# A two-layer graph network on one core: next nodes, table rows and output made inside the edge loop, and twelve gather slots

### Which function is being tuned?

```python
# x: (3125, 128) f32; src, dst: (50000,) i32, dst sorted and quadratically dense at low nodes; edge: (50000, 64)
def cgconv(x, src, dst, edge, Wf, bf, Ws, bs, gamma, beta, rmean, rvar):
    z = concatenate([x[dst], x[src], edge], axis=-1)
    msg = sigmoid(z @ Wf + bf) * softplus(z @ Ws + bs)
    summed = segment_sum(msg, dst, n)
    cnt = segment_sum(ones, dst, n)
    out = summed / maximum(cnt, 1.0)[:, None]
    out = (out - rmean) * rsqrt(rvar + 1e-5) * gamma + beta
    return out + x

h = maximum(layernorm(x), 0.0)
h = cgconv(h, ..., layer 1)
h = cgconv(h, ..., layer 2)
return x + h
```

### Which lines change?

The nodes stay in one transposed array (`nodes_t`, feature by node). Each of the first 23 chunks is a unit, the last two together are one more. `DUE` lists, from the expected density of targets, the quad with which a chunk is complete; the kernel falls to its general path where the data says otherwise. A few quads after that, TensorE turns the counts into a column, VectorE inverts it, TensorE spreads it over the partitions, and VectorE makes the next nodes in two steps (`settle`). In layer 1 the unit's rows of both second tables follow and are stored, in layer 2 its output rows. Each layer has its own tables. There are twelve gather slots (six of one-hots), indices are read straight from `src_i`, and the loops of all engines are written out.

```diff
-SL = 6
+SL = 12
+HS = 6
+def due(c):
+    return math.ceil(N_EDGES / QE * math.sqrt(P * (c + 1) / N_NODES) + MARGIN) - 1
+SINGLE = sum(due(c) <= QUADS - 3 for c in range(CH))
+UNITS = SINGLE + 1
+DUE = [due(k) for k in range(SINGLE)]
+BEHIND = 11
...
# GpSimd
-                        nc.gpsimd.tensor_copy(idx[:, v // ES, :], src_i[:, bass.ds((t2 * SL + v) * TQ, ES * TQ)])\
-                            .then_inc(idx_set, 1)
+                    for n in range(QUADS):
+                        m = n + l * QUADS
...
+                        if m >= SL:
+                            pool.wait_ge(z_ready, m - SL + 1)
+                        for k in range(tiles(m)):
+                            t = n * TQ + k
                             nc.gpsimd.indirect_dma_start(
-                                gath[:, u, k, :], None, b_table,
-                                bass.IndirectOffsetOnAxis(ap=idx[:, u // ES, u % ES * TQ + k:u % ES * TQ + k + 1],
-                                                          axis=0)).then_inc(gath_in[u], 16)
+                                gath(m % SL)[:, k, :], None, b_tables[l],
+                                bass.IndirectOffsetOnAxis(ap=src_i[:, t:t + 1], axis=0)).then_inc(gath_in[m % SL], 16)
...
# TensorE
-                for c in range(2 * CH):
-                    nc.tensor.matmul(bank[c % TP][:, 0:Z], (acc[:, 0] if l else h_t)[:, c * P:(c + 1) * P], ...)
-                    fold(0)
+            def column(k):
+                for j, c in enumerate(chunks(k)):
+                    mm = nc.tensor.matmul(small(k)[:, j:j + 1], acc[:, 1, c * P:(c + 1) * P], ident[:, 0:1], ...)
+            def spread(l, k):
+                for j, c in enumerate(chunks(k)):
+                    mm = nc.tensor.matmul(small(k)[:, j * P:(j + 1) * P], inv[:, c:c + 1].to_broadcast((P, P)), ident[:], ...)
+            def product(k, to):
+                nc.tensor.matmul(to[:, 0:2 * Z], nodes_t[:, k * P:(k + 1) * P],
+                                 w_node[:, 1].rearrange("p s j f -> p (s j f)"), start=True, stop=False)
+                nc.tensor.matmul(to[:, 0:Z], ones_row[:], bias[0:1, 1].rearrange("p j f -> p (j f)"), ...)
+            def fold(k):
+                nc.tensor.matmul(to, nodes_t[:, k * P:(k + 1) * P], ident[:], start=True, stop=False)
+                nc.tensor.matmul(to, ident[:], x_rows[:, k, :], ...)
+                    for n in range(QUADS):
+                        z_products(n)
+                        if n >= 2:
+                            sums(n - 2)
+                        if l == 0:
+                            if n - 5 in DUE:
+                                product(DUE.index(n - 5), ps_n)
+                            if n - 3 in DUE:
+                                column(k)
+                            if n - 4 in DUE:
+                                spread(0, DUE.index(n - 4))
+                        else:
+                            if n - 4 in DUE:
+                                fold(DUE.index(n - 4))
+                            if n - 3 in DUE:
+                                spread(1, DUE.index(n - 3))
...
# VectorE
-                    for s, rows_ready in ((1, b_rows), (0, a_rows)):
-                        for c in range(CH):
-                            nc.vector.scalar_tensor_tensor(ahead[:, c, s, :], bank[c % TP][:, 0:Z], inv[:, c:c + 1],
-                                                           ahead[:, c, s, :], ALU.mult, ALU.add)
+            def invert(k):
+                nc.vector.tensor_scalar(edges_col[:, at], small(k)[:, 0:len(chunks(k))], 1.0, None, ALU.max)
+                nc.vector.reciprocal(inv[:, at], edges_col[:, at]).then_inc(inv_ready, 1)
+            def settle(l, k):
+                nc.vector.scalar_tensor_tensor(acc[:, 0, at], acc[:, 0, at], bn_scale[:, l:l + 1],
+                                               small(k)[:, 0:at.stop - at.start], ALU.mult, ALU.mult)
+                nc.vector.scalar_tensor_tensor(nodes_t[:, at], acc[:, 0, at], bn_shift[:, l:l + 1],
+                                               nodes_t[:, at], ALU.add, ALU.add).then_inc(nodes_ready, 1)
...
# SyncE
+            def store_next(k):
+                for s, table in ((1, b_tables[1]), (0, a_tables[1])):
+                    sp.dma_start(table[k * P:(k + 1) * P, :], stage[:, k % NS, s, :]).then_inc(staged_out[k % NS], 16)
+            def store_out(k):
+                sp.dma_start(out[k * P:(k + 1) * P, :], x_rows[:, k, :]).then_inc(out_sent, 16)
+                        if n - BEHIND in DUE:
+                            store(DUE.index(n - BEHIND))
```

More of the change, by code:

```diff
@@ L26 @@
+import math
 from contextlib import ExitStack
@@ L178, in build, with chunks, cols, small @@
         turn_bank = [ps_s[0], ps_s[1], ps_t]
-        ahead_bank = [ps_n, ps_t]
         bank = [ps_z[i][:, 2 * j:2 * j + 2, :].rearrange("p t z -> p (t z)") for i in range(2) for j in range(2)]
         bank.append(ps_n[:, :])
+        last_rows = z[:, 0].rearrange("p (c s) z -> p c s z", s=2)
+        pair = range(SINGLE, CH)
+        def chunks(k):
+            return range(k, k + 1) if k < SINGLE else pair
+        def cols(k):
+            return slice(chunks(k).start * P, chunks(k).stop * P)
+        def small(k):
+            return ps_n if k < SINGLE - 1 else bank[0] if k < SINGLE else bank[1]
+        def tiles(m):
+            return TQ - (TILES - FULL) if m % QUADS == QUADS - 1 else TQ
+        def groups(m):
+            return [range(g * TG, min(g * TG + TG, tiles(m))) for g in range(GQ)]
         x_in = [sem(f"x_in{g}") for g in range(NG)]
@@ L248, in build @@
         g_acc = sem("g_acc")
-        edges_done = sem("edges_done")
-        out_ready = sem("out_ready")
+        counts_mm = sem("counts_mm")
+        half_mm = sem("half_mm")
+        column_mm = sem("column_mm")
+        inv_part = sem("inv_part")
+        inv_ready = sem("inv_ready")
+        spread_mm = sem("spread_mm")
+        node_part = sem("node_part")
+        nodes_ready = sem("nodes_ready")
+        next_mm = sem("next_mm")
+        next_rows = sem("next_rows")
+        staged_out = [sem(f"staged_out{i}") for i in range(NS)]
+        pair_mm = sem("pair_mm")
+        pair_b_rows = sem("pair_b_rows")
+        pair_a_rows = sem("pair_a_rows")
+        b_pair_out = sem("b_pair_out")
+        a_pair_out = sem("a_pair_out")
+        fold_mm = sem("fold_mm")
+        out_rows = sem("out_rows")
+        pair_fold_mm = sem("pair_fold_mm")
+        pair_out_rows = sem("pair_out_rows")
         out_sent = sem("out_sent")
@@ L255, in build, with gathered, loads, added @@
         IDX_LOADS, W_LOADS = 3 * 16, 4 * 16
+        IOTAS = 5 + SINGLE + 1
         ACT_GROUPS = 3
         DVE_GROUPS = NG - ACT_GROUPS
[L258 to L287, removed]
+        def gathered(m):
+            return 16 * sum(tiles(q) for q in range(m % SL, m + 1, SL))
+        def loads(m, each=1):
+            return 16 * each * (m // ES + 1)
+        def added(m, g):
+            return GQ * m + g + 1 + (GQ if m >= QUADS - 1 else 0)
+        def staged(k):
+            return 32 * (k // NS)
         def first_then_rest(eng, body, n):
@@ L345, in _ @@
             sp.dma_start(src_i[:], src_cols).then_inc(idx_in, 16)
[L347 to L361, removed]
-            for l in range(2):
[L364 to L392, removed]
-                def fast():
-                    steps(sp, load, 0, 0)
@@ new lines, in edges @@
+            def edges(m):
+                at = (m % QUADS) * QE
+                sp.dma_start(left[W:P, m % ES, :], edge_t[:, at:at + QE]).then_inc(edge_in[m % ES], 16)
+            for m in range(ES):
+                targets(sp, m)
+                edges(m)
+            def store_next(k):
+                sp.wait_ge(next_rows, k + 1)
+                for s, table in ((1, b_tables[1]), (0, a_tables[1])):
+                    sp.dma_start(table[k * P:(k + 1) * P, :], stage[:, k % NS, s, :]).then_inc(staged_out[k % NS], 16)
@@ new lines, in _ @@
+            for l in range(2):
+                store = store_out if l else store_next
+                def fast():
+                    for n in range(QUADS):
+                        m = n + l * QUADS
+                        if n >= ES:
+                            sp.wait_ge(z_mm, m - ES + 1)
+                            edges(m)
+                        rows = [first_row(sp, n * GQ + k) for k in range(GQ)]
+                        if n == 0 and l == 0:
+                            sp.wait_ge(a_out, 16 * len(STORES))
+                        for k in range(GQ):
+                            sp.dma_start(right[0:W, m % ES, k, :], a_tables[l][bass.ds(rows[k], W), :])\
+                                .then_inc(win_in[m % ES], 16)
+                        if n - BEHIND in DUE:
+                            store(DUE.index(n - BEHIND))
+                    if l == 0:
+                        for m in range(QUADS, QUADS + ES):
+                            sp.wait_ge(z_mm, m - ES + 1)
```

(155 more changed lines are left out.)

572 lines of the change are left out of this document (279 added, 293 removed).

### What does the profiler show before the change?

How to read it: one execution, slowest core, us unless ns; L and a number is a source line. 1 busy time by engine, 2 the same in 40 slices (tenths; PEclk the granted TensorE clock), 3 DMA queues, 4 the chain that set the end, 5 groups by cost and what they waited for, 6 DMA issues and landing times. The chain is left out here.

```text
span 1087.4 us, 21419 instructions
## 1 busy us (share of the span) xinstructions
PE 831.7 (76%) x3955; PEld 651.2 (60%) x3955; DVE 868.9 (80%) x1785; ACT 589.0 (54%) x876; POOL 778.6 (72%) x864
## 2 busy tenths in 40 slices
PE   3988888788777787878787777776777777767775
PEld 3656676566555666656576655555566556555655
DVE  6869988888878878888798987877787777877785
ACT  4467655656556556555503655555555555555562
POOL 1677777777777777777427777777777777777770
PEclk9999988988889878898798988889877888888886
DMA  5867666666666666666467766666666666666652
GB/s 149 297 188 204 196 184 178 184 178 183 183 183 176 179 177 189 178 184 181 122 204 225 205 184 182 182 180 183 182 175 176 184 181 179 176 182 183 179 160 78
DMA packets 120947, 197.76 MB, mean 182 GB/s; under 512 B 25889, under 2 KB 70486, under 8 KB 120918
## 3 DMA queue, kind: packets, MB, share of 16 engines
q0 software_dynamic: 37536, 102.55, 33.7%
q1 hardware_dynamic: 68182, 69.98, 21.4%
q10 hardware_dynamic: 15200, 24.92, 7.9%
HBM read 182.63 MB, written 14.71 MB: 181 GB/s over the span
## 5 line engine op out<-in xcount | busy, mean ns | idle before, releaser
L471 POOL DMA_INDIRECT work<-b_table,idx x782 | 752.0, 962 | 246.0 <-issue 213.6
L597 PE MATMUL ps_z<-right,left 128*128 128x256 f32 x1568 | 482.6, 462 | 41.6 <-DVE hot L964 38.5
L720 ACT ACTIVATE work<-work 128x1024 f32<-128x1024 f32 x196 | 207.1, 1057 | 432.5 <-DVE work L911 426.7
L597 PEld LDWEIGHTS ps_z<-right,left 128*128 128x128 f32 x1568 | 342.7, 229 | 117.9 <-issue 36.3
L611 PE MATMUL ps_s<-hot,msg 128*128 128x64 f32 x1568 | 249.2, 304 | 187.0 <-DVE msg L930 99.2
L611 PEld LDWEIGHTS ps_s<-hot,msg 128*128 128x128 f32 x1568 | 230.3, 215 | 259.1 <-DVE acc L944 112.3
L911 DVE TENSOR_TENSOR work<-ps_z,work 128x1024 f32<-128x1024 f32 x196 | 239.5, 1222 | 131.4 <-issue 80.9
L920 DVE SCALAR_TENSOR_TENSOR ps_t<-ps_t,work 128x512 f32<-128x512 f32 x196 | 136.7, 697 | 42.3 <-issue 37.7
L958 DVE SCALAR_TENSOR_TENSOR left<-dst_b,target,ps_s 64x256 f32<-64x256 int32 x392 | 168.0, 466 | 2.0 <-issue 1.0
L930 DVE TENSOR_TENSOR msg<-work,ps_t 128x512 f32<-128x512 f32 x196 | 134.9, 688 | 19.2 <-DVE ps_t L920 2.7
L724 ACT ACTIVATE work<-work 128x512 f32<-128x512 f32 x196 | 123.5, 630 | 6.2
(11 more groups left out here) (96 smaller groups left out, 262.0 us busy)
## 6 DMA issues: line engine op xcount, KB each, us to landing
left<-in_edge_t SPq DMA_DIRECT2D x196, 128.0 KB
right<-a_table SPq DMA_DIRECT2D x392, 64.0 KB
dst_b<-in_dst_row ACTq DMA_DIRECT2D x190, 128.0 KB
work<-b_table,idx POOLq DMA_INDIRECT x782
b_table<-work SPq DMA_DIRECT2D x4, 640.0 KB, 3.3
a_table<-work SPq DMA_DIRECT2D x4, 640.0 KB, 4.7
b_table<-node SPq DMA_DIRECT2D x4, 640.0 KB, 3.4
a_table<-node SPq DMA_DIRECT2D x4, 640.0 KB, 4.2
```

Source lines behind the costliest of these rows:

```text
L471: nc.gpsimd.indirect_dma_start(gath[:, u, k, :], None, b_table, bass.IndirectOffsetOnAxis(ap=idx[:, u // ES, u % ES * TQ + k:u % ES * TQ + ...
L597: mm = nc.tensor.matmul(ps_z[u % 2][:, k, :], left[:, u % ES, k * P:(k + 1) * P], right[:, u % ES, k // TG, :], start=True, stop=True)
L720: nc.scalar.activation(lnz[:, h], z[:, h], ACT.Exp).then_inc(exp_ready, 1)
```

### What were the times without the change?

| | |
|---|---|
| median of three runs | 1088.93 us |
| the profiled execution: its own time / its span | 1089.22 us / 1087.4 us |
| VectorE busy | 868.9 us (80%) |
| TensorE busy, products | 831.7 us (76%) |
| GpSimd busy | 778.6 us (72%) |
| ScalarE busy | 589.0 us (54%) |
| mean granted TensorE clock, share of full speed | 0.862 |
| DMA | 197.76 MB, 182 GB/s on average |

### What was predicted before the run?

GpSimd's gather issue was taken to bound both layers. From 1088.9 us, 17 between the layers, 8 at the end and 6 for index copies came off, 1 was added: 1059; predicted 1058 us, range 1047 to 1073.

### What happened to the run time?

New time over old: 0.987, so faster.

The changed kernel takes 1075.55 us (median of four runs, 1071.6 to 1076.6), the kernel before 1089.16 us in the same comparison: a ratio of 0.987, 95% interval 0.9844 to 0.9896. It is faster by 1.3%, less than half of the forecast gain, and above the forecast range.

What follows compares the result with a forecast made beforehand.

Steps and rivals of the forecast that it cites:

- largest term: Between the layers: 23 of 25 chunks leave the 31.7 us stretch, about 15 us stay, 17 saved.
- the reading of the bound: Both layers: GpSimd's gather issue sets the time, at 0.962 us a gather on average.
- Gathers bound both layers: Both runs of 391 gathers: 0.962 us each, gaps almost all issue, not a wait for a slot or data.
- More slots buy almost nothing: Gather slots in both layers: gaps are issue rather than waits for a slot, so extra slots gain almost nothing.
- 17 us between the layers: Last gather of layer 1 to first of layer 2: 31.7 us becomes about 15, 17 saved.
- an allowance of 1: Near a layer's end: extra unit work inside the loop may make VectorE, 80% busy, lag; 1 us allowed.
- 8 us at the end: Last gather to last output store: with one unit left to fold, some 12 us remain, 8 saved.
- 6 us from the index copies: GpSimd's stream: 66 index copies go, with the small waits tied to them, about 6 us saved.
- an unpriced allowance for waits: GpSimd's stream: small waits tied to the 66 index copies, counted within about 6 us without their own figure.
- The rival with a longer loop period: Loop: period rises over 0.17 us a quad in 196 quads; at 0.25, about 1107 us; chance of slower 0.07.
- stalls on instruction loading: Loops: written-out programs stall loading instructions, raising the period by over 0.17 us a quad; chance of slower 0.07.

### Why was the prediction wrong in its largest term?

The forecast was 1058 us, within 1047 to 1073; the measured time is 1075.55 us, faster than before by 1.3%. The direction and the reading of the bound held, the largest term of the sum did not.

**Gathers bound both layers: held.** GpSimd issues 782 gathers at 0.95 us each with gaps of 0.30 us, almost all of them issue. The extra units inside the loop did not lengthen it: the 391 gathers of layer 1 took 495.9 us before, 494.3 after, and 494.8 with the first 22 units of layer 1 left out.

**More slots buy almost nothing: held.** With six slots put back the kernel took 1074.17 us, and its gathers 493.9 us in each layer, though VectorE was up to 6.8 us behind them over the last 18 quads of layer 1.

**17 us between the layers: the step that failed.** The argument was that 23 of 25 chunks leave this stretch, so that the last quad's chain of 11 us, less 2 for three tiles in place of four, and 6 us of finishing remain, about 15 us. It was 30.3 us, after 31.7 before: the sizes of three parts were wrong, a lag of 5.7 us where the old 2.1 and an allowance of 1 stood, a chain of 14.8 us where 7 were left, and 9.8 us of finishing where 6 were estimated. The removed work did leave: from the last addition into acc to the first gather of layer 2 the time fell from 20.6 to 9.8 us, though not to 6. What came in its place is this:

- VectorE reached the last quad late. Before, it added the gathered rows 2.1 us after the last gather had ended, after the change 5.7 us. The forecast allowed 1 us for all of this. With the work of the first 22 units left out of layer 1 (layer 2 then reads layer 1's tables) the lag was 2.6 us and the stretch 23.9 us; 3.1 of these 6.4 us are the lag. With only their products, copies and stores left out, but every unit still inverted and settled, the lag was 2.8 us and the stretch 25.3 us. So it is not VectorE's added arithmetic but the product with its copy and stores. The trace shows a way: each unit's product and copy use the PSUM bank of the next unit's column, units come due every second quad at the end, and VectorE waited 7.6 us in six places for such columns, against 0.4 us in one without products. How much each of the three is worth is not separated. Part of the lag in the profiled execution is TensorE's clock, 0.51 from 530 to 535 us: the longest of these waits was 1.95 us there, and 1.05 us at the same unit in another kernel, at a clock of 1.00, whose last lag was 4.5 us. That lag is still above the 2.8 us or less of every kernel without the products. By the Trainium skill, page "Perfetto Trace Analysis", section "Tensor Engine Instruction (MATMUL, LD_WEIGHTS)", TensorE can pull weight loads ahead of matmuls in flight, while VectorE, ScalarE and GpSimd take their instructions strictly in order. The trace agrees for VectorE: the messages of a quad started only behind the inversion that had waited 1.95 us.
- Some 2 us of lag are there without any unit. By the Trainium skill, page "DMA: Bandwidth & Descriptors", section "Anatomy of one DMA — SWDGE (gpsimd) path", a DMA from GpSimd has a fixed cost of about 2.0 us, mostly the receipt of its write. The traces are near it: the adding of the rows starts at the earliest 1.8 us, in the kernel before's last quad 2.1 us, after GpSimd has ended its part of the last gather.
- The last quad's chain grew from 9.0 to 14.8 us, where 7 were assumed. Until the last messages are made it takes 8.4 us in place of 5.9, with 1.68 us of issue in it where VectorE reads four window rows. From there to the last addition it takes 6.4 us in place of 3.1: a product of 3.2 us stands ahead of the last unit's column, for which VectorE waits 3.33 us, and the counts have their own additions. With the messages put ahead of the inversion, the message sums together and the product last, and nothing else changed, the chain took 12.6 us. The stretch was then 26.7 us, also by the shorter lag. With three tiles in place of four the adding fell only from 1.23 to 0.94 us, and the ScalarE steps by some 0.1 to 0.2 us each.
- Finishing took 9.8 us where 6 were estimated: 1.9 us until the nodes are ready, 1.5 us until TensorE begins the four products, 2.6 us to the issue of the store, and 3.8 us from there to the first gather.

**8 us at the end: nearly held, 6.6 us.** From the last gather to the last output store 20.3 us were to become 12, and became 14.7. In layer 2 a unit is a spread, two settling steps, a fold and a copy of 0.27 us, and no product of 512 columns; VectorE was on time there (2.1 us after the last gather). From the last addition to the end of the span the time fell from 13.4 to 5.3 us; from the adding of the rows to the last addition it rose from 8.6 to 10.1.

**6 us from the index copies: about 3.8 us.** The forecast's own figures, 0.07 us more than the usual gap for each of 66 copies, give 4.6 us; the rest was an unpriced allowance for waits. The 3.8 us are what both runs of gathers became shorter. No run isolates the copies, and the gathers of layer 2 took from 492.9 to 495.7 us in the changed kernel and its variants, which issue them alike.

**The rival with a longer loop period fell.** It named VectorE and TensorE waiting for each other, which is what happened. But it looked for the price in the period of the loop, which GpSimd sets, and not in the stretch behind it. Its other half, stalls on instruction loading, did not lengthen the period either: the gathers of layer 1 took 494.3 us with the loops written out, 495.9 before.

The main cause, then: the kernel became faster because layer 2's output is made inside the loop (6.6 us of 13.3, read from the two traces), with 3.8 us from the gathers' own stream. It did not become much faster, because between the layers VectorE came 3.6 us later to the last quad and the last quad's chain was 5.8 us longer, against 10.9 us that the change took out behind it. That layer 1's units cause the lag is shown by leaving them out; of the longer chain, changing the order of the steps shows 2.2 us, and the rest is read from rows.

What stays open. The TensorE clock was at 0.50 of full speed, 1.2 of 2.4 GHz, from 545 to 555 us in the changed kernel, where the kernel before ran most of its 50 table products, from 550 us on, at 1.00. The four products of the last pair took 3.40 us in the changed kernel and 1.99 us in the one with the other order, at 0.86. How much of the stretch a full clock would give back was not tried. In the changed kernel these products also began 1.5 us after their nodes were ready, behind the branch that ends the loop. Moved ahead of it they began 0.06 us after, but with the units left out they did so behind the branch too. By the Trainium skill, page "Runtime: NRT & Kernel Launch", section "Instruction fetch mechanics", a taken branch to a target outside the fetched pages stalls until it is fetched; the runs neither show nor exclude this.

### What carries over to other kernels?

Work moved from behind a loop into it is free only if the engines that end the loop arrive on time: where another engine sets the period, delays may not show in the loop at all, and the lag that stands at its end is paid once, there. Look for what the moved work shares with its neighbour (a PSUM bank, an in-order queue) at the moment it comes due most often, and price the last iteration's chain with the new steps in it, step by step from rows. When a stretch is emptied, add up what is left in it from rows before believing the difference.

### What did the runs show of the hardware?

Where VectorE reads four window rows into registers, it was idle for 1.44 to 1.46 us in the two kernels that make the last messages before the inversion, and the profile calls it "issue". In the loop two such reads a quad stand behind the adding of the gathered rows, and there the next step began 0.05 us after the adding had ended (526.06 to 526.11 us in the changed kernel).

TensorE's clock followed what stood between the layers. The windows of five microseconds in the changed kernel (after the bounds and the length: busy time and instructions of TensorE's products, its weight loads, VectorE, ScalarE and GpSimd, then the granted clock, the DMA share and GB/s), and its products of the last pair in the timeline:

```profile
545.00:550.00 5.00, 4.78 (x12) 2.44 (x12) 1.47 (x6) 0.59 (x1) 0.00 (x0) 0.50 0.00 0
550.00:555.00 5.00, 2.43 (x9) 2.02 (x9) 1.52 (x5) 0.00 (x0) 1.86 (x1) 0.50 0.19 59
```

```profile
554.55 3.40 PE L735 MATMUL ps_z<-w_node,nodes_t 128*128 128x256 f32 x8 [2.57 <-issue]
```

The same windows of the kernel before:

```profile
545.00:550.00 5.00, 4.13 (x10) 3.01 (x10) 4.40 (x6) 0.00 (x0) 0.00 (x0) 0.64 0.01 2
550.00:555.00 5.00, 4.32 (x20) 3.78 (x21) 4.96 (x14) 0.00 (x0) 2.90 (x2) 1.00 0.38 123
```

TensorE's waits for VectorE lie ahead of the low clock in the one, the dense table products ahead of the full clock in the other: here a stretch emptied of work ran what was left in it at half the clock. It need not: with the product of chunk 22 put directly ahead of the last pair's products, these took 1.99 us in place of 3.40, at a clock of 0.86 from 550 to 555 us.

With all loops written out the instruction queue moved 0.59 MB in place of 0.15, and the gathers kept their 0.95 us and 0.30 us. The page's queues in the changed kernel:

```profile
q0 software_dynamic: 37536, 102.55, 34.4%
...
q8 instruction: 36, 0.59, 0.2%
```

Runs of one kernel spread by 0.54% (1068.2 to 1074.0 us for one variant), the kernel before in one comparison by 0.84% (1085.1 to 1094.2 us). No edit moved the changed kernel's time by more than 0.54%; the stretches of the traces told the edits apart, the times did not.
